# Expert slots of two mixture layers: weights move past stationary tokens, and the inner rows are turned back

**Profile.** How to read it: one execution, slowest core, us unless ns; L and a number is a source line. 1 busy time by engine, 2 the same in 40 slices (tenths; PEclk the granted TensorE clock), 3 DMA queues, 4 the chain that set the end, 5 groups by cost and what they waited for, 6 DMA issues and landing times.

```text
span 1423.6 us, 22709 instructions
## 1 busy us (share of the span) xinstructions
PE 1178.6 (83%) x7822; PEld 1033.9 (73%) x7823; DVE 796.1 (56%) x1819; ACT 516.7 (36%) x847; POOL 310.0 (22%) x270
## 2 busy tenths in 40 slices
PE   4926999569999993588499999569998998687998
PEld 3913898458888882578388888458987897586886
DVE  6876566634444444798645555374545467565443
ACT  2403333223333332465145555343334343344210
POOL 2022233012322220000123333102330332242001
PEclk9956999779999996689699999879999999798999
DMA  3422450630010012460611111311201420213000
GB/s 118 154 84 77 157 198 32 194 108 30 33 33 30 29 28 87 163 240 12 224 34 41 41 37 41 93 77 59 79 12 75 163 79 12 93 47 94 23 26 30
DMA packets 57210, 113.46 MB, mean 80 GB/s; under 512 B 9587, under 2 KB 40085, under 8 KB 56369
## 3 DMA queue, kind: packets, MB, share of 16 engines
q1 hardware_dynamic: 49489, 92.72, 18.9%
q0 software_dynamic: 7648, 19.77, 4.3%
HBM read 94.16 MB, written 18.29 MB: 79 GB/s over the span
## 4 chain that ended last, share of the span: by engine, by line
PE 63%; DVE 13%; issue 12%; DMA 5%; POOL 3%; ACT 2%; SPq 2%; DVEq 0%; POOLq 0%; ACTq 0%
PE psum L1344 16%; PE psum L522 12%; PE psum L524 10%; PE psum L523 10%; PE psum L1361 3%; PE psum L648 3%; PE psum L1338 3%; DMA adj_rows<-in_adj 1%; SPq L1238 1%; DVE pt_lo L920 1%; DVE normed L545 1%; DVE stats L529 1%; PE psum L1325 1%; DVE probs L880 1%; DVE probs L866 1%
## 5 line engine op out<-in xcount | busy, mean ns | idle before, releaser
L1344 PE MATMUL psum<-slot_xt,slot_w 128*128 128x128 f32 x1856 | 241.6, 284 | 0.0
L1344 PEld LDWEIGHTS psum<-slot_xt,slot_w 128*128 128x128 f32 x1856 | 219.4, 194 | 26.9 <-issue 26.9
L767 ACT CAST pt_hi<-psum 128x512 fp32r<-128x512 f32 (+1 forms) x165 | 87.3, 552 | 220.4 <-PE psum L648 173.6
L1014 POOL TENSOR_TENSOR probs<-probs,adj_rows 128x1354 f32<-128x1354 f32 x33 | 96.1, 2911 | 269.3 <-ACT probs L757 269.3
L920 DVE TENSOR_TENSOR pt_lo<-psum,pt_hi 128x512 fp32r<-128x512 f32 x132 | 81.0, 639 | 126.0 <-ACT pt_hi L767 125.9
L522 PE MATMUL psum<-values_hi,pt_hi 128*128 128x256 f32 x484 | 141.1, 292 | 10.3 <-DVE pt_lo L920 10.3
L524 PE MATMUL psum<-values_hi,pt_lo 128*128 128x256 f32 x484 | 136.8, 283 | 0.0
L523 PE MATMUL psum<-values_lo,pt_hi 128*128 128x256 f32 x484 | 136.4, 282 | 0.0
L1641 POOL DMA_INDIRECT y_rows<-slot_y,target_row x58 | 57.3, 988 | 297.5 <-DVE slot_y L1589 297.5
L567 PE MATMUL psum<-ident,normed 128*128 128x128 f32 x154 | 32.2, 372 | 95.9 <-DVE normed L545 79.7
L1412 ACT CAST down_hi<-expert_w 128x1024 fp32r x58 | 60.6, 1045 | 114.9 <-PE psum L1361 94.3
(11 more groups left out here) (389 smaller groups left out, 2880.1 us busy)
## 6 DMA issues: line engine op xcount, KB each, us to landing
adj_rows<-in_adj SPq DMA_DIRECT2D x50, 677.0 KB, 4.5
expert_w<-in_L_ffn_W SPq DMA_DIRECT2D x16, 1024.0 KB, 10.6
expert_w<-in_L_ffn_Wgu SPq DMA_DIRECT2D x8, 1024.0 KB, 9.5
gathered<-y_rows SPq DMA_DIRECT2D x8, 512.0 KB, 5.6
expert_w<-in_L_ffn_Wd SPq DMA_DIRECT2D x8, 512.0 KB, 9.8
routed_raw<-in_f_routed_out SPq DMA_DIRECT2D x4, 1024.0 KB, 9.1
x_rows<-normed SPq DMA_DIRECT2D x2, 1408.0 KB, 6.7
in_raw<-in_f_in SPq DMA_DIRECT2D x2, 1024.0 KB, 7.7
```

The lines of the kernel that those rows point to most:

```text
L767: a.copy(pt_hi[:, n_ % NPT, 0:w_], src).then_inc(s.pt_hi_ready, 1)
L1014: ins = p.tensor_tensor(probs[:, r % NPROB, 0:N], probs[:, r % NPROB, 0:N], adj_rows[:, r % NADJ, :], ALU.mult)
L1344: ins = pe.matmul(o, slot_w[parity][:, kb, at:at + P], slot_xt[:, parity, kb, :], start=False, stop=b == 3 and kb == KD - 1)
```

**Timings so far.**

| what | before |
| --- | --- |
| median of three runs | 1427.79 us |
| the profiled execution's own time | 1425.36 us |
| its span in the profile | 1423.6 us |
| mean granted TensorE clock | 0.908 |
| TensorE busy (matmul) | 1178.6 us, 83% |
| VectorE busy | 796.1 us, 56% |
| ScalarE busy | 516.7 us, 36% |
| L1_ffn slots, window 298 to 548 us: TensorE, VectorE, ScalarE busy | 246.27, 101.64, 83.75 us, clock 0.99 |
| L2_ffn slots, window 715 to 910 us: TensorE, VectorE, ScalarE busy | 191.54, 102.50, 101.56 us, clock 0.99 |

**Reference program.**

```python
# L1_ffn: D = 256, F = 1024, E = 8, K = 2
for e in range(E):
    h = relu(t @ W1[e] + b1[e])          # 256 -> 1024
    y = h @ W2[e] + b2[e]                # 1024 -> 256
    out = out + combine[:, e:e + 1] * y
...
# L2_ffn: D_HIDDEN = 512, 8 experts, top 2
gu = einsum('nd,edh->enh', xf, Wgu) + bgu   # 256 -> 1024
g, u = split(gu, 2, axis=-1)
h = silu(g) * u                             # 512
eo = einsum('enh,ehd->end', h, Wd) + bd     # 512 -> 256
out = einsum('end,ne->nd', eo, comb)
```

**Change tried.** The turned rows (`xt`) become the stationary operand of the up product, and the f32 up weights move from where they were loaded, 512 columns at a time; the bias is added by a product of a 24-row selector with all biases. The inner values therefore come out with rows on the partitions. After the activation (`slot_h`) TensorE turns them back (`turn_h`), 8 blocks in L1_ffn and 4 in L2_ffn, and they are copied from PSUM. The copies of the up weights are gone. The down weights are still split in L1_ffn, and no longer in L2_ffn, where four f32 products stand in place of twelve f32r ones. The up and down weights have semaphores of their own. The store of the normed rows is issued by ScalarE, after its copies of the turned rows, and no longer by SyncE ahead of the weight loads, and VectorE waits for it before it makes `slot_hot`.

```diff
-            def up(k, parity, early=False):
+            def up(k):
                 e = expert(k)
-                pe.wait_ge(s.xt_ready, begun["xt_ready"] + k + 1)
-                pe.wait_ge(s.w_kept_s, begun["w_kept_s"] + k + 1)
-                pe.wait_ge(s.w_kept_v, begun["w_kept_v"] + k + 1)
...
+                pe.wait_ge(s.xt_kept, begun["xt_kept"] + k + 1)
                 for c in range(2):
-                    pe.matmul(psum[:, 2 * parity + c, :], one(bias12[:, e, c, :]),
-                              block_of[:].rearrange("p b n -> p (b n)"), start=True, stop=False)
-                    for b in range(4):
-                        o = psum[:, 2 * parity + c, b * P:(b + 1) * P]
-                        at = (4 * c + b) * P
-                        for kb in range(KD):
-                            ins = pe.matmul(o, slot_w[parity][:, kb, at:at + P], slot_xt[:, parity, kb, :],
-                                            start=False, stop=b == 3 and kb == KD - 1)
-                    ins.then_inc(s.h_ready, 1)
+                    cols = slice(c * BANK, (c + 1) * BANK)
+                    for kb in range(KD):
+                        pe.matmul(psum[:, c, :], xt[:, kb, :], one(up_w[:, e, kb, cols]), start=kb == 0, stop=False)
+                    pe.matmul(psum[:, c, :], one(sel_rows[:, e, :]), bias_rows24[:, cols], start=False, stop=True).then_inc(
+                        s.h_ready, 1)
+
+            def turn_h(k):
+                for c in range(NH_):
+                    pe.wait_ge(s.h_kept, begun["h_kept"] + k * NH_ + c + 1)
+                    for j in range(4):
+                        ins = pe.transpose(psum[:, 3 + c, j * P:(j + 1) * P], slot_h[:, (4 * c + j) * P:(4 * c + j + 1) * P],
+                                           ident[:])
+                    ins.then_inc(s.h_turned, 1)
 
-            def down_(k, parity):
+            def down_(k):
...
-                for b in range(4):
-                    ins = product(pe, o, pairs(ht_hi, ht_lo)(slice(None), parity, slice(b * P, (b + 1) * P)),
-                                  pairs(down_hi, down_lo)(slice(None), b, slice(None)), False, b == HB - 1)
-                for b in range(4, HB):
+                for b in range(split):
+                    product(pe, o, pairs(ht_hi, ht_lo)(slice(None), slice(b * P, (b + 1) * P)),
+                            pairs(down_hi, down_lo)(slice(None), b, slice(None)), b == 0, False)
+                for b in range(split, HB):
+                    pe.matmul(o, ht_rest[:, (b - split) * P:(b - split + 1) * P], one(down[x][:, e, b, :]), start=b == 0, stop=False)
+                pe.matmul(o, one(sel_rows[:, e, :]), bias_rows24[:, 1024:1024 + D], start=False, stop=True).then_inc(s.y_ready, 1)
 
-            def step(k, parity, half, early=False, last=False):
+            def step(k, parity, half, last=False):
-                up(k, parity, early)
+                up(k)
                 if not last:
                     turn_x(k + 1, 1 - parity, half + parity)
-                down_(k - 1, 1 - parity)
+                down_(k - 1)
+                turn_h(k)
...
@@ ScalarE
+            store_rows(a, x, rows_at[x])
...
+            def active(k, c):
+                a.wait_ge(s.h_ready, begun["h_ready"] + k * 2 + c + 1)
+                if x == "L1_ffn":
+                    a.activation(slot_h[:, c * BANK:(c + 1) * BANK], psum[:, c, :], ACT.Relu).then_inc(s.h_kept, 1)
+                else:
+                    a.activation(slot_silu[:], psum[:, 0, :], ACT.Silu).then_inc(s.silu_kept, 1)
...
+            def keep_h(k):
+                if split:
+                    a.wait_ge(s.h_turned, begun["h_turned"] + k * NH_ + 1)
+                    a.copy(ht_hi[:], psum[:, 3, :]).then_inc(s.ht_hi, 1)
+                a.wait_ge(s.h_turned, begun["h_turned"] + (k + 1) * NH_)
+                a.copy(ht_rest[:], psum[:, 2 + NH_, :]).then_inc(s.ht_kept, 1)
+
+            def step(k, first=False, last=False):
+                active(k, 0)
+                if NH_ == 2:
+                    active(k, 1)
                 if not last:
+                    keep_x(k + 1)
+                if split:
+                    split_down(k, first)
+                keep_h(k)
...
@@ VectorE
+            v.wait_ge(s.rows_stored, begun["rows_stored"] + 16)
             vstep(v, v.tensor_tensor(slot_hot[:], const(place_slot, SLOTS), each(split_pos_b[:, 0], SLOTS), ALU.is_equal))
...
+            def step(k, parity, half, first=False):
+                if x == "L2_ffn":
+                    gated(k)
+                if not first:
+                    keep_y(k - 1, 1 - parity, half)
+                if split:
+                    split_down(k)
+                    keep_h(k)
...
@@ SyncE
                     spread_biases(sp, x)
-                    store_rows(sp, x, rows_at[x])
                     for e in range(up_ahead[x], E):
                         load_up(sp, x, e)
```

More of the change, by code:

```diff
@@ L111, in build @@
         first, second = choice[:, 0], choice[:, 1]
+        expert_pick = keep("expert_pick", [3 * E, E])
         gate = keep("gate", [P, TILES, 2])
@@ L219, in build @@
         expert_w = m("expert_w", [P, E * 4096])
[L220 to L228, removed]
+        sel_rows = m("sel_rows", [3 * E, E, P], BF16)
+        bias_rows24 = m("bias_rows24", [3 * E, 1024 + D], BF16)
+        router_raw = m("router_raw", [P, KD, E])
+        router_b = m("router_b", [P, E])
         m_at = m.at
@@ L231, in build @@
         m2 = Area(m_at)
+        m2.at = max(m.at, m2.at)
         slot_x = m2("slot_x", [P, 2, D])
[L233 to L237, removed]
+        xt = m2("xt", [P, KD, P])
+        slot_silu = m2("slot_silu", [P, BANK])
         slot_y = m2("slot_y", [P, 2, D])
-        slot_w = [m2("slot_w0", [P, KD, 1024]), Area(normed_at)("slot_w1", [P, KD, 1024])]
-        slot_silu = Area(shared_at + 4 * E * 3072)("slot_silu", [P, BANK])
-        m5 = Area(m_at + 4 * 4 * D)
+        down_hi = m2("down_hi", [P, 4, D], F32R)
+        down_lo = m2("down_lo", [P, 4, D], F32R)
+        m5 = Area(normed_at)
         place_hot = m5("place_hot", [P, 2 * TILES, P], BF16)
@@ L246, in build @@
         slot_vals = m5("slot_vals", [P, 2 * TILES, 2, SLOTS], BF16)
-        m3 = Area(max(m.at, m2.at, m5.at))
-        router_raw = m3("router_raw", [P, KD, E])
-        router_b = m3("router_b", [P, E])
+        m6 = Area(normed_at)
+        slot_h = m6("slot_h", [P, 1024])
+        ht_hi = m6("ht_hi", [P, BANK], F32R)
+        ht_lo = m6("ht_lo", [P, BANK], F32R)
+        ht_rest = m6("ht_rest", [P, BANK])
+        assert max(m5.at, m6.at) <= shared_at
         m4 = Area(shared_at)
@@ L435, in build @@
             x_turned = sem("moe_x_turned")
-            w_kept_s = sem("moe_w_kept_s")
-            w_kept_v = sem("moe_w_kept_v")
-            xt_ready = sem("moe_xt_ready")
+            down_loaded = sem("moe_down_loaded")
+            sel_ready = sem("moe_sel_ready")
+            xt_kept = sem("moe_xt_kept")
             h_ready = sem("moe_h_ready")
             silu_kept = sem("moe_silu_kept")
[L441 to L445, removed]
+            h_kept = sem("moe_h_kept")
+            h_turned = sem("moe_h_turned")
+            ht_hi = sem("moe_ht_hi")
+            ht_lo = sem("moe_ht_lo")
+            ht_kept = sem("moe_ht_kept")
+            down_hi = sem("moe_down_hi")
+            down_lo = sem("moe_down_lo")
             y_ready = sem("moe_y_ready")
@@ L1194, in build @@
         TURNS = list(range(0, TILES, 2))
[L1195 to L1199, removed]
+        H_CHUNKS_OF = {"L1_ffn": 2, "L2_ffn": 1}
+        SPLIT_DOWN = {"L1_ffn": True, "L2_ffn": False}
+        moe_counts = dict(w_loaded=16 * E, down_loaded=16 * E, b_spread=16 * 6, sel_ready=1, item_ready=len(TURNS) + 1, item_hi=len(TURNS),
+                          logits=1, gap=1, gap_exp=1, chosen=1, counted=1, placed=1, rows_stored=16, hot_ready=2, mapped=1,
+                          sources_ready=1, x_turned=SLOTS, xt_kept=SLOTS, h_ready=2 * SLOTS, silu_kept=0, h_kept=2 * SLOTS, h_turned=2 * SLOTS, ht_hi=SLOTS,
+                          ht_lo=SLOTS, ht_kept=SLOTS, down_hi=SLOTS, down_lo=SLOTS, y_ready=SLOTS, y_kept=SLOTS, y_scaled=NG)
         for i, x in enumerate(moe_layers):
@@ L1237, in load_down @@
         def load_down(q, x, e):
-            q.dma_start(down[x][:, e], d[MOE[x][2]][e].rearrange("(k p) n -> p k n", p=P)).then_inc(ml[x].w_loaded, 16)
+            q.dma_start(down[x][:, e], d[MOE[x][2]][e].rearrange("(k p) n -> p k n", p=P)).then_inc(ml[x].down_loaded, 16)
         up_ahead = {"L1_ffn": min(E, (attention_at - shared_at) // (4 * UP)) if "L1_gnn" in stages else 0,
@@ L1247, in spread_biases @@
             s, scratch = ml[x], bias_scratch[moe_layers.index(x)]
-            blocks = scratch[:, 0:E * 8, :].rearrange("i (e b) n -> i e b n", b=4)
-            for b in range(4):
-                q.dma_start(bias12[3 * b:3 * b + 3].rearrange("i e c n -> i (e c) n"), blocks[:, :, b, :]).then_inc(
```

(188 more changed lines are left out.)

14 lines of the change are left out of this document (2 added, 12 removed).

**Predicted.** TensorE was taken to bound the two loops over 29 expert slots. From 1427.8 us, +10 for L1_ffn slots, +6 for L2_ffn slots and -1 at the ends gave 1443 us, range 1431 to 1453.

**After the run.** New time over old: 1.0196, so slower.

The changed kernel takes 1457.64 us (median of four runs, 1452.0 to 1459.68) against 1427.97 us for the kernel before (four runs, 1426.98 to 1431.98). The ratio is 1.0196, 95% interval 1.0162 to 1.023: slower by 29.7 us. The forecast was 1443 us.

What follows compares the result with a forecast made beforehand.

Steps and rivals of the forecast that it cites:

- TensorE sets the slot: In both expert-slot loops TensorE alone bounds the time; VectorE and ScalarE wait, so their saving is off the path.
- Turning back costs TensorE about 0.95 us and 0.55 us a slot: Added transposes of inner rows: eight per L1_ffn slot cost about 0.95 us, four per L2_ffn slot 0.55 us.
- The up product falls from 4.60 to about 4.0 us: Each slot's up product: four 512-column f32 products, 3.45 us, plus two bias products of 0.2 to 0.3 us; 0.6 us saved.
- The L2_ffn down product costs 0.25 to 0.4 us more: In each L2_ffn slot, twelve f32r products, 1.5 us, become four f32 ones at 1.75 to 1.9 us.
- The ends: Layer ends: earlier start gains 3 us in L1, 1 in L2; each last slot loses about 1.5 us; about -1 in all.
- 0.35 and 0.20: Net TensorE time added per slot: 0.35 us in L1_ffn (+10 us over 29 slots), 0.2 in L2_ffn (+6 us).
- The rival that wide products take the up product to 3.6 us, and the kernel to 1414: Fewer hand-overs, transposes hidden at 0.7 us: both slots 0.2 us shorter, 1414 us; chance of over 0.5% faster 0.12.

**Why the prediction was wrong.**

**What was forecast.** 1443 us, 15 us slower, from 1431 to 1453: the direction was right, and the size was half of the 29.7 us measured (1427.97 to 1457.64). The main cause of the loss is the turning back of the inner rows, 35 us of TensorE's time. The step that failed is the saving that was to pay for most of it, 0.6 us in each up product.

**TensorE sets the slot: right.** In 240 us of L1_ffn slots TensorE is busy 238.98 us before and 239.89 after. VectorE and ScalarE lost 111 and 44 us of busy time and it bought nothing in the slots.

**Turning back costs TensorE about 0.95 us and 0.55 us a slot: right in kind, and the main cause of the loss.** It measured 0.83 us in L1_ffn and 0.39 in L2_ffn, or 24.1 + 11.3 = 35 us over 29 slots each, 8 us less than forecast. With one of every four of these transposes made, the changed kernel took 1430.0 us instead of 1457.64, and a slot lost 0.64 us in L1_ffn with six transposes and 0.32 in L2_ffn with three.

**The up product falls from 4.60 to about 4.0 us: the step that failed.** It went from 4.40 to 4.47 us. Two things were mis-sized.
- The 4.60 was the first half, 2.30 us, doubled. The second half, followed by transposes and not by a bf16 bias product, took 2.10 us (424.66 to 426.76).
- The product after was priced at its steps plus 0.2 to 0.3 us for each bias product. The steps were right: with the up bias left out the weight loads of the eight records stand 0.43 us apart. But a bf16 bias product among f32 ones costs more than its columns. Without the two of them a slot is 0.97 us shorter, 0.49 us for each, and the kernel took 1397.55 us, 60 less. Half an up product is 0.10 us for the first weight load, which nothing hides, 4 x 0.43 us, 0.09 us before the bias's weights are loaded, and 0.32 us for the bias until the next load begins: 2.23 us.

The f32 records of 512 columns step at 0.43 us. The Trainium skill, "TensorE: Matmul & The Clock Gate", section "Back-to-back issue gap", gives about 216 ns as the isolated gap of one matmul of 512 columns, and the trace agrees for these records if each counts its columns twice (by its formula an estimate of 429 ns). For the bias product between f32 ones the run measured 0.49 us, and the measurement decides.

**Why fewer, wider products gain so little.** Both forms push the same f32 columns through TensorE: 8 products of 128 columns in a half before, 2 of 512 after. In the form of before a record of 128 columns steps at 0.116 us, against 0.43 / 4 = 0.107 for as many columns in a wide one. The 32 records of a slot have 0.009 us each to give, 0.3 us in all, and the unhidden first load of each half takes part of that back. The weight loads, cut to a quarter, had been hidden. The bias is no dearer than it was: the first half of before holds 2.30 - 16 x 0.116 = 0.44 us for its own. The forecast priced it too low, but the change did not make it worse. Where one part ends and the next begins moved too: turning the next slot's rows fell from 0.42 to 0.17 us, as it no longer stands ahead of a bf16 product, which the forecast left out. Taken together, the up product and this turning fell from 4.82 to 4.64 us, so the saving was 0.18 us a slot and not 0.6, which is 24 us over 58 slots.

**The L2_ffn down product costs 0.25 to 0.4 us more: right.** It measured 0.31 us (1.83 to 2.14), and with the f32r products put back there the L2_ffn slot fell from 7.16 to 6.87 us.

**The ends: too small.** About 1 us of net gain was forecast, from an earlier start of 3 and 1 us less a loss of 1.5 us in each last slot. The start in L1_ffn came 4.8 us earlier: the gathered rows were there 2.6 us sooner after the router load, and 2.2 us went as the first up product no longer waits for the last weights to land and for its own to be copied (ScalarE began these copies at 295.50 us, when the weights were there, and TensorE began at 297.90). The sooner rows fit the store's new place, since SyncE issued the weight loads 3.4 us after the router load and not 6.3, and the DMA engines were through with them sooner (their busy share from 288 to 292 us was 0.69, where it was 1.10 before); no run shows this by itself. In L2_ffn nothing was gained at the start. Its last slot took 2.4 us less and not 1.5 more: the kernel before had waited there too, 2.91 us for the split of the down weights, against 0.78 us for a copy after. About 1.1 us of it is TensorE's clock. The last down product of before ran at the lower of the two clock levels for the most part (granted clock 0.57 from 909 to 913 us), with its f32r products 0.21 us apart and not 0.119, and in the changed kernel the clock was 1.00 there. Whether the wait brought the clock down is open: with the split put back into the changed kernel TensorE waited 2.62 us at this place, and its clock stayed at 1.00.

**The sum again.** With 0.65 and 0.51 us a slot in place of 0.35 and 0.20, and ends of -4.6 and -2.5 in place of -1: 18.8 + 14.8 - 7.1 = 26.5 us, as the two layers in the traces have it (14.2 + 12.3). The miss of 15 us is what is left of errors that partly offset each other: the forecast saved 24 us too much in the up product, and took 8 us too much for the turning and 6 us too little for the gain at the ends. With the up product alone priced right it would have been 1467 us, too slow by 9. The timed medians differ by 29.7 us. The profiled execution of the changed kernel was the fastest of its four (1452.0 us, the others 1457.6 to 1459.7), and the remaining 3 us lie within that spread. The traces of six versions reach the first expert layer between 257.2 and 262.1 us, all ahead of anything that the change touches in the slots.

**The rival that wide products take the up product to 3.6 us, and the kernel to 1414.** It fell: the up product took 4.47 us. Its own terms, 0.2 us off each of 58 slots and the start 4 us earlier, come to 1412 us and not 1414.

**What to carry to other kernels.**

Where TensorE has no gaps, price a rearranged product by its columns times the records that each product leaves first: making f32 products wider saved only the small overhead of each record (0.009 us for 128 columns), and copies taken off engines that were waiting anyway saved nothing in the slots. A changed operand order is paid for by whatever turns the result back, and every transpose adds in full (here 0.107 us). And price each part from one weight load to the next in the very order of the new kernel, since a bf16 product between f32 ones cost 0.49 us, twice what its columns alone would.

**What the runs showed of the hardware.**

- A bf16 product of 512 columns (24 rows) between f32 products cost 0.49 us of TensorE's time: its weight load began only when the f32 record ahead of it was through its columns (0.95 us after the load before, 430.86 to 431.81, with two records of 0.43 between), and the next f32 weight load began 0.32 us after its own. Among f32 products each weight load began while the record before still ran. No run separates the type of this product from its few rows as the reason.
- An f32 product stepped at 0.43 us for each of its two records at 512 columns, about 0.216 at 256 and 0.116 at 128. The moving operand's address was read at run time for the first two and fixed for the third.
- Transposes of 128x128 f32 blocks, in a row, took 0.107 us each and left one record, where an f32 product of as many columns leaves two of 0.116 us.
